# Inputs laid out for their use on the host, and routing weights turned in two pieces, in a fusion layer of eight batches

## The diff under test

The host hands over the tokens, the gate matrix and the weights turned, and joins small inputs in arrays that one transfer loads. The transposes of gates, expert, head and down weights and tokens go, with their copies out of PSUM. The gates are loaded straight into their place, in eight transfers that are issued at once. The 9 routing transposes of a batch become one for each part of the batch (6 and 3 tiles); the rows in memory are now ordered by tile, expert and token, so that each load of routing weights reads three runs of 128 tokens for each partition instead of one run of 384 (or 334). In the last batch VectorE takes every other weighting of the hidden units from GpSimd. The list of turns is another one.

```diff
-        w_rows = nc.dram_tensor("w_rows", (B, NE, TP), F32, kind="Internal").ap()
+        w_rows = nc.dram_tensor("w_rows", (B, NT, NE, P), F32, kind="Internal").ap()
...
+        def load_x(sp, b):
+            for h in range(2):
+                sp.dma_start(x_rows[C * h:C * h + C, :], x[b:b + 1, :, :].rearrange("a c t -> (a c) t")).then_inc(x_in, 16)
+
         def first_loads(sp):
...
-            sp.dma_start(ident[:, :], c_ident).then_inc(p_id, 16)
-            sp.dma_start(xin, x[0:1, :, :, :].rearrange("a o (t p) f -> p (a o t) f", p=P)).then_inc(x_in, 16)
...
+            sp.dma_start(stage, tok_w.rearrange("p (a c) -> p a c", a=2)).then_inc(p_tok, 16)
+            sp.dma_start(flat[:, 0:512], tok_a).then_inc(p_tok, 16)
+            load_x(sp, 0)
+            sp.dma_start(tok_s[:, :], tok_c).then_inc(p_tok_c, 16)
+            sp.dma_start(table_s[:, :], table).then_inc(p_id, 16)
...
         def load_gate(act, t):
-            act.dma_start(gate_rows[t % 4], gamma[t * P:(t + 1) * P, :]).then_inc(p_g[t % 4], 16)
+            act.dma_start(gT[:, t, :], gamma[t * P:(t + 1) * P, :]).then_inc(p_g[t], 16)
...
-        S_NAMES = ["gates"] * (2 * NTI) + ["consts", "heads"] + ["rows"] * 6 + ["down"] * 2 + ["ready"]
+        S_NAMES = ["consts", "heads"] + ["rows"] * 6 + ["ready"]
...
-                parts(dve, (w1_s, w3_s)[j // 3], cs, PS[:, k, 0:cs.stop - cs.start]).then_inc(p_rows, 1)
+                parts(dve, (w1_s, w3_s)[j // 3], cs, wstage[j // 3][:, cs], "setup").then_inc(p_rows, 1)
...
@@ mix_tensor @@
-            for c in range(2):
-                k = xr.next()
-                banks.fill(k, x_cols, upto(x_cols, c + 1))
-                for t in range(4):
-                    m = pe.transpose(PS[:, k, tile(t)], hi_lo_of(hi_lo, 4 * c + t), ident[:, :])
-                m.then_inc(x_turned, 1)
-                yield "turn"
@@ mix_scalar @@
-            act.activation(r(hi_lo[:, 0:NTI, 0, :]), xin, ACT.Copy).then_inc(x_split, 1)
...
-                act.activation(xb[:, half(c)], PS[:, k, :], ACT.Copy).then_inc(x_cols, 1)
+                act.activation(xb[:, half(c)], x_rows[:, half(c)], ACT.Copy).then_inc(x_hi, 1)
@@ mix_vector @@
-            dve.tensor_tensor(r(hi_lo[:, 0:NTI, 1, :]), xin, hi_lo[:, 0:NTI, 0, :], ALU.subtract).then_inc(x_split, 1)
...
+                dve.tensor_tensor(xb[C:P, half(c)], x_rows[C:P, half(c)], f(xb[C:P, half(c)]), ALU.subtract).then_inc(x_lo, 1)
@@ post_tensor @@
+                k = vr.next()
+                banks.fill(k, w_cols, upto(w_cols, part.n + 1))
+                pe.transpose(PS[0:NE * part.m, k, 0:P], flat3(wt[:, part.ts, :]), ident[:, :]).then_inc(w_turned, 1)
                 for c in part.chunks:
-                    k = vr.next()
-                    banks.fill(k, w_cols, upto(w_cols, c + 1))
-                    for t in range(3):
-                        m = pe.transpose(PS[0:NE, k, tile(t)], wt[:, 3 * c + t, :], ident[:, :])
-                    m.then_inc(w_turned, 1)
                     yield "turn"
@@ experts_vector @@
+                    if b == B - 1 and u % 2 == 0 and u:
...
+                        dve.tensor_tensor(hid[0:gv, v % HIDS, 0:wide], ring_y[0:gv, v % 4, 0:wide],
+                                          hid[0:gv, v % HIDS, 0:wide], ALU.mult).then_inc(e_hid_v, 1)
@@ post_sync @@
-                        sp.dma_start(w_rows[b, :, cs], wT[:, cs]).then_inc(w_out[part.n], 16)
+                        sp.dma_start(w_rows[b, part.ts, :, :].rearrange("t e p -> (t e) p"), wT[0:NE * part.m, tile(part.n)])\
+                            .then_inc(w_out[part.n], 16)
@@ experts_sync @@
-                    sp.dma_start(hid[p0:p1, u % HIDS, 0:WIDTH[c]],
-                                 w_rows[b, e:e + 1, c * CW:c * CW + WIDTH[c]].broadcast_to([p1 - p0, WIDTH[c]]))\
+                    sp.dma_start(hid[p0:p1, u % HIDS, :].rearrange("p (t q) -> p t q", t=3),
+                                 w_rows[b, 3 * c:3 * c + 3, e:e + 1, :].rearrange("t e q -> e t q").broadcast_to([p1 - p0, 3, P]))\
                         .then_inc(e_weigh[u % HIDS], 16)
@@ experts_pool @@
-                    if u < NC3 * NG:
+                    if u < NC3 * NG and (b < B - 1 or u % 2 == 0):
@@ the list of turns @@
-            "w1 x2 u1 w1 u1 v2 w1 u2 x1 w1 y2 x1 u1 x1 u1 x1 u1 v1 x1 w1 x2 w1 x1 y1 u1 w1 x1 u2 y1 u1 w1 u5 "
+            "w1 x1 v1 u1 x2 y1 u1 v2 y1 w1 v1 x1 w2 u1 w1 x1 v1 x1 u1 x1 u1 x1 u1 x1 u1 w1 x1 u1 x1 u1 x1 w1 "
...
-        BEHIND = {"x": 0, "u": 20, "y": 76, "v": 75, "w": 61}
+        BEHIND = {"x": 0, "u": 23, "y": 77, "v": 77, "w": 62}
```

More of the change, by code:

```diff
@@ L189, in early_fusion_kernel @@
         PS = ctx.enter_context(nc.psum_tensor("PS", [P, 8, HALF], F32))
[L192 to L195, removed]
+        x_in = sem("x_in", 48)
+        x_hi = sem("x_hi", 2)
+        x_lo = sem("x_lo", 2)
         kq_sum = sem("kq_sum", 4)
@@ L411, in early_fusion_kernel @@
         p_w2_in = sem("p_w2_in")
-        p_g = [sem("p_g%d" % i) for i in range(4)]
+        p_g = [sem("p_g%d" % i) for i in range(NTI)]
         p_set = sem("p_set")
@@ L430, in early_fusion_kernel @@
-        gate_rows = [gates_flat[:, 0:T_IMG], gates_flat[:, T_IMG:2 * T_IMG],
-                     pair_y[:, :, :, :].rearrange("p a t c -> p (a t c)")[:, 0:T_IMG], region[:, 2112:2112 + T_IMG]]
-        stage = hi_lo_u[:, :, :, :].rearrange("p t a c -> p t (a c)")
+        p_ch_s = sem("p_ch_s")
+        COUNT = {"set": 0, "chain": 0, "setup": 0}
+        flat = xv[0:C, :, :].rearrange("p t c -> p (t c)")
+        tok_f, attn_k, tok_o = flat[:, 0:384], flat[:, 384:448], flat[:, 448:512]
+        stage = hi_lo_u[:, :, :, :].rearrange("p t a c -> p (t a c)")[:, 0:P].rearrange("p (a c) -> p a c", a=2)
@@ L433, in early_fusion_kernel @@
         ring_flat = ring_y[:, :, :].rearrange("p a b -> p (a b)")
[L434 to L437, removed]
+        wstage = [ring_flat[:, NG * P * i:NG * P * (i + 1)] for i in range(2)]
         flat_Y = Y[:, :, :].rearrange("p t c -> p (t c)")
-        above_f, qkv_f = flat_Y[:, 0:P], flat_Y[:, P:P + 256]
+        above_f, wo_f, rw_f, qkv_f = (flat_Y[:, a:b] for a, b in ((0, P), (P, P + C), (192, 200), (200, 456)))
@@ L483, in first_loads @@
-            load(ln1_b[:, :], row(ln1_w).broadcast_to([P, C]))
-            load(ln2_b[:, :], row(ln2_w).broadcast_to([P, C]))
+            sp.dma_start(flat_Y[:, 0:328], head).then_inc(p_in, 16)
             for w, dst, loaded in ((w1, wstage[0], p_rows_in[0]), (w3, wstage[1], p_rows_in[1])):
-                rows = w.rearrange("e k c -> (e k) c")
                 for h in range(2):
-                    sp.dma_start(dst[:, 0:NG - 1, h, :], rows[0:(NG - 1) * P, :].rearrange("(g p) c -> p g c", p=P))\
-                        .then_inc(loaded, 16)
-                    sp.dma_start(dst[0:GW[-1], NG - 1, h, :], rows[(NG - 1) * P:FH, :]).then_inc(loaded, 16)
@@ L492, in first_loads @@
-            sp.wait_ge(p_gt, 12)
-            sp.dma_start(w2stage.rearrange("c (e k) -> c e k", e=NE), w2.rearrange("e c k -> c e k")).then_inc(p_w2_in, 16)
+                    sp.dma_start(dst[C * h:C * h + C, 0:FH], w).then_inc(loaded, 16)
+            full = (NG - 1) * P
+            sp.dma_start(w2_s[:, 0:NG - 1, :], w2[0:full, :].rearrange("(g p) c -> p g c", p=P)).then_inc(p_w2_in, 16)
+            sp.dma_start(w2_s[0:GW[-1], NG - 1, :], w2[full:FH, :]).then_inc(p_w2_in, 16)
         def load_gate(act, t):
-            act.dma_start(gate_rows[t % 4], gamma[t * P:(t + 1) * P, :]).then_inc(p_g[t % 4], 16)
+            act.dma_start(gT[:, t, :], gamma[t * P:(t + 1) * P, :]).then_inc(p_g[t], 16)
@@ L508, in first_sets @@
             put(f(side_s[:, :, :]), 0.0)
-            put(qkv_f, 0.0)
+            put(qkv_f[:, P + 96:256], 0.0)
             put(f(xb[:, T_IMG:TP]), 0.0)
@@ L529, in first_products @@
[L529 to L538, removed]
+            k = Lender(banks, "first", 0).next()
+            pe.wait_ge(p_tok, 32)
+            banks.fill(k, p_dv, 1)
+            pe.matmul(PS[:, k, 0:C], tok_f[:, 0:P], tok_o, start=True, stop=True)
@@ new lines, in first_products, with link, parts @@
+            pe.matmul(PS[:, k, C:P], tok_f[:, P:2 * P], attn_k, start=True, stop=True)
+            pe.matmul(PS[:, k, P:P + C], tok_f[:, 256:384], tok_o, start=True, stop=True).then_inc(p_pe, 1)
+        def link(dve, ins, chain="chain"):
+            own = p_ch if chain == "chain" else p_ch_s
+            COUNT[chain] += 1
+            ins.then_inc(own, 1)
+            dve.wait_ge(own, COUNT[chain])
+        def parts(dve, w, cs, src, chain="chain"):
+            link(dve, dve.tensor_copy(w[:, 0, cs], src), chain)
@@ L550, in first_weights @@
-            for w, k in ((tk_s, 1), (tq_s, 0)):
-                for h in range(2):
-                    parts(dve, w, slice(C * h, C * h + C), stage[:, k, 0:C])
+            k = Lent("first", 0).next()
+            dve.wait_ge(p_tok, 32)
+            for w, i in ((tk_s, 1), (tq_s, 0)):
+                for h in range(2):
```

(161 more changed lines are left out.)

186 lines of the change are left out of this document (34 added, 152 removed), and 14 rows, old and new, of the table TURNS_OF_A_BATCH.

## The program it belongs to

```python
q, k, v = x @ Wq + bq, x @ Wk + bk, x @ Wv + bv
y = (gamma * (q @ k.T)) @ v @ Wo + bo            # gamma: 1024 x 1024, the same for all batches
h = concat(where(y >= 0, y, a * y), txt)         # 1101 tokens
n = layernorm(h)
h = h + softmax((n @ aWq.T) @ (n @ aWk.T).T / 8) @ n
x = layernorm(h)
z = x + causal_attention(rmsnorm(x, ln1)) @ wo.T # 4 heads, 2 key heads, rotary
flat = rmsnorm(z, ln2)
w = top-2 of softmax(flat @ router.T), normalised, 0 elsewhere  # 1101 x 8
out = sum over e of w[:, e] * ((silu(flat @ w1[e].T) * (flat @ w3[e].T)) @ w2[e].T)
result = h + z + out                             # 8 experts of 170 hidden units
```

## Where the time went without the edit

| what | before |
|---|---|
| median of 3 runs (lowest to highest) | 1391.33 us (1387.99 to 1393.51) |
| profiled execution: own time; span in the trace | 1390.31 us; 1388.6 us |
| busy in the span: TensorE, its weight loads | 91%, 67% |
| busy in the span: VectorE, ScalarE, GpSimd | 69%, 52%, 44% |
| TensorE busy, 0 to 30, 30 to 60, 60 to 90 us | 11.2, 28.5, 16.0 us |
| TensorE busy, 200 to 360 us | 153.7 us of 160 us, granted clock 1.00 |
| TensorE busy, 1330 to 1360, 1360 to 1389 us | 22.2, 18.6 us |
| DMA queue of SyncE | 64120 packets, 55.17 MB |

### Profiler output for the unedited kernel

The page is one execution under the profiler, slowest core; times in us unless marked ns, Lnnn a source line. Parts: engine busy times, 40 slices in busy tenths (PEclk is TensorE's granted clock), DMA queues, the critical chain, the costliest instruction groups (busy, mean ns, idle before and its releaser), DMA issues.

```text
span 1388.6 us, 22776 instructions
## 1 busy us (share of the span) xinstructions
PE 1264.9 (91%) x8011; PEld 924.0 (67%) x8011; DVE 951.5 (69%) x2107; ACT 726.4 (52%) x1456; POOL 606.5 (44%) x624
## 2 busy tenths in 40 slices
PE   4686989899998999999999999999999999998876
PEld 3464657676776767676776767677676767666554
DVE  2444766796759867697658967597668967598253
ACT  3333356554665456554656456564656446552642
POOL 1601441466217651457216662367315652262244
PEclk9988999999999999999999999999999999999998
DMA  5100000320013100230012200230002200130032
GB/s 163 36 0 9 1 1 1 82 89 14 10 36 96 54 9 1 76 92 18 9 36 85 64 9 1 59 99 27 9 20 91 75 9 1 47 105 26 9 100 83
DMA packets 65384, 60.81 MB, mean 44 GB/s; under 512 B 30456, under 2 KB 64184, under 8 KB 65272
## 3 DMA queue, kind: packets, MB, share of 16 engines
q1 hardware_dynamic: 64120, 55.17, 13.9%
q10 hardware_dynamic: 1152, 4.19, 0.9%
HBM read 56.79 MB, written 2.55 MB: 43 GB/s over the span
## 4 chain that ended last, share of the span: by engine, by line
PE 63%; DVE 13%; issue 7%; ACT 6%; POOL 5%; DMA 4%; SPq 2%; POOLq 0%; DVEq 0%; ACTq 0%
PE PS L698 13%; PE PS L699 11%; PE PS L1326 6%; PE PS L1382 6%; PE PS L1364 5%; PE PS L837 4%; PE PS L759 4%; PE PS L1469 4%; PE PS L693 4%; DMA ring_y<-w_rows 3%; DVE ring_y L1820 2%; DVE nmp_y L1618 2%; ACT ring_y L1519 2%; POOL ring_y L1931 2%; DVE region L1169 2%
## 5 line engine op out<-in xcount | busy, mean ns | idle before, releaser
L1931 POOL TENSOR_TENSOR ring_y<-ring_y 128x384 f32<-128x384 f32 (+3 forms) x264 | 271.8, 1045 | 202.6 <-DVE ring_y L1820 139.6
L1519 ACT ACTIVATE ring_y<-PS 128x668 f32<-128x668 f32 (+5 forms) x288 | 182.2, 669 | 88.5 <-PE PS L1364 87.8
L1584 ACT ACTIVATE ring_y<-PS 128x384 f32<-128x384 f32 (+3 forms) x264 | 124.2, 476 | 147.0 <-PE PS L699 140.1
L1279 POOL TENSOR_TENSOR ring<-ring,gT 128x512 f32<-128x512 f32 x128 | 162.8, 1291 | 84.9 <-ACT ring L912 84.2
L1618 DVE TENSOR_REDUCE nmp_y<-PS 128x2 f32<-128x736 f32 (+4 forms) x176 | 168.9, 990 | 40.6 <-PE PS L1331 21.7
L698 PE MATMUL PS<-fT,w_s 128*128 128x384 f32 (+2 forms) x528 | 184.9, 352 | 1.2 <-DVE ring_y L1820 0.8
L699 PE MATMUL PS<-fT,w_s 128*128 128x384 f32 (+2 forms) x528 | 173.7, 331 | 0.0
L1820 DVE TENSOR_TENSOR ring_y<-PS,ring_y 128x384 f32<-128x384 f32 (+3 forms) x264 | 136.8, 530 | 38.8 <-ACT ring_y L1584 35.2
L1326 PE MATMUL PS<-kT,qT 128*128 128x368 f32 (+5 forms) x480 | 144.0, 380 | 10.3 <-DVE ring_y L1820 5.5
L1364 PE MATMUL PS<-qT,kT 128*128 128x334 f32 (+2 forms) x576 | 138.0, 333 | 5.3 <-ACT ring_y L1519 3.3
L698 PE MATMUL PS<-qa,ka 128*128 128x384 f32 (+2 forms) x344 | 133.9, 391 | 1.2 <-ACT qb L941 0.6
(11 more groups left out here) (239 smaller groups left out, 2593.8 us busy)
## 6 DMA issues: line engine op xcount, KB each, us to landing
ring_y<-w_rows SPq DMA_DIRECT2D x48, 192.0 KB
ring_y<-w_rows SPq DMA_DIRECT2D x24, 167.0 KB
ring_y<-w_rows SPq DMA_DIRECT2D x16, 189.0 KB
ring_y<-w_rows SPq DMA_DIRECT2D x16, 186.0 KB
ring_y<-w_rows SPq DMA_DIRECT2D x16, 135.0 KB
ring_y<-w_rows SPq DMA_DIRECT2D x16, 132.0 KB
ring_y<-w_rows SPq DMA_DIRECT2D x16, 129.0 KB
qp<-in_L_tok_d_gamma_batched ACTq DMA_DIRECT2D x4, 512.0 KB, 4.4
```

The costliest lines, as they stand in the source:

```text
L1279: pool.tensor_tensor(ring[:, n % 6, :], ring[:, n % 6, :], gT[:, n % NTI, half(n // NTI)], ALU.mult)\
L1519: act.activation(heads_of(u // 2)[0:key, :, p, keep:WIDTH[c]], PS[0:key, k:k + 2, keep:WIDTH[c]], ACT.Exp, scale=HD ** -0.5).then_inc(bx_e ...
L1584: act.activation(ring_y[0:GW[g], u % 4, 0:wide], PS[0:GW[g], k, 0:wide], ACT.Silu).then_inc(e_silu, 1)
L1931: pool.tensor_tensor(hid[0:gw, u % HIDS, 0:wide], ring_y[0:gw, u % 4, 0:wide], hid[0:gw, u % HIDS, 0:wide], ALU.mult)\
```

## Expected

The prediction took TensorE to bound the kernel from about 200 us on. Start 17, batches 15 and tail 3 us made 35 us less: 1391 - 35 = 1356 us, range 1336 to 1376 us.

## Timing with the edit

The edit cost 4.0% of the run time.

The changed kernel takes 1445.76 us (median of 4 runs, 1440.71 to 1451.48) against 1389.66 us of the kernel before: 56.1 us more, a ratio of 1.0401 with a 95% interval of 1.0353 to 1.045. The profiled execution took 1447.69 us, its span is 1446.0 us.

The account below looks back on a forecast made before the run.

Parts of the forecast that it names:

- the start: Set-up and first batch: fewer, larger loads and no set-up transposes in the mixing, 11 + 6 = 17 us less.
- the batches: Seven batches that follow one another: 2.4 us less TensorE work per batch, counted as 15 us less.
- the tail: Last batch's experts: VectorE taking half of GpSimd's weighting, set against three pieces per partition in each load, 3 us less.
- The rival sentence: Tail waits of 18.6 us and each batch's first load double: some 74 us more, 1430 us; slower had chance 0.05.
- The saving on TensorE: Each batch: token transposes (1.2 us) go, routing transposes fall from 1.5 to 0.3 us, 2.4 us less TensorE work.
- Its first part: Front of the start: tokens and weights there by about 8 us, scores beginning near 15 instead of 26.42 us, 11 us less.
- The second part: First batch's mixing: without set-up transposes, paced by GpSimd's gating of 20.4 us, 25 instead of 31 us, 6 us less.

## Afterwards

### Why the prediction was wrong

The prediction gave 1356 us (35 us less); the kernel takes 1445.76 us (56 us more). It named the cause that decided, but as an unlikely rival, and with another working than the traces show. Term by term: the start, forecast at 17 us less, gave nothing that can be seen; the batches, forecast at 15 us less, took 28.7 us more over six of them and 8.1 us more over the next; the tail, forecast at 3 us less, took 20.6 us more.

**The main cause is the three-piece loads of routing weights.** Each load of weights for 128 hidden units moves three runs of 512 bytes for each partition instead of one of 1536. With this alone undone the kernel takes 1414.98 us instead of 1445.76 us; with this alone put into the kernel before, it takes 1427.4 us instead of 1389.76 us. GpSimd's waits for these loads between 200 and 1300 us are 2.5 us before, 55.8 us after, 13.5 us with one run back and 64.6 us with three runs in the kernel before. TensorE waits behind GpSimd: 8.8 us before, 41.3 us after, 20.8 us with one run back. With three runs in the kernel before it is 16.6 us, about half of what its batches lose; the trace does not name the rest.

**The step that failed first** is the tail's sum: "I put the two against each other and count 3 us less". VectorE's help and the larger number of pieces were set equal with no row for either. The tail became 20.6 us longer. In its chain the waits for loads grew only from 26.2 to 29.1 us; the commands with which SyncE issues the loads grew from 8.7 to 25.4 us, and were back at 8.3 us with one run. VectorE's share is worth nothing measurable (with one run the kernel takes 25.2 us more than the kernel before with it, 24.5 us more without), since the tail before waited for data and not for GpSimd's own time: the loads of 10.44 and 8.13 us in the chain said so. Easing an engine that waits for a transfer brought nothing.

**The steady batches were left out of that step.** The prediction let the loads act in the tail only. With one run back a batch takes 160.3 us instead of 163.1 us, so 17 us of what the three runs cost lie in six steady batches, and 14 us in the tail. The rival sentence, loads that double, came to 1430 us; it was given 5% beside a chance of 90% for the gain. That it came within 16 us of the measured time is in part luck: the tail's loads did not double, the issues between them grew. It also rested on a wrong row: the 7.3 us in front of GpSimd's first weighting of a batch were taken for a load, but the trace calls them issue, that is, it shows no wait there, and their longest is 7.3 us in the changed kernel too. What grew were waits that hardly showed before (2.5 us), which fits loads that had landed just in time. How much time they had to spare no row of before told, since they show no landing time for these loads, and a price left open on the chain should have widened the range to both sides.

**The saving on TensorE**, 2.4 us of transposes for each batch on the engine that bounds the kernel, was right as a count of matmuls and wrong as busy time. Fifteen matmuls for each batch went (the two routing transposes that stayed took 0.6 us, not 0.3 us), but over five full batches TensorE was busy for 762.7 us before, for 765.1 us in the changed kernel, and for 760.5 us with one run, the old list of turns, the old columns and half of the token load: at best 0.5 us less for each batch. Why so little was saved is not shown. In that last kernel a batch took 160.2 us instead of 158.3 us. One new wait is named there: the transposes had stood between VectorE's split of the tokens and its use, and without them TensorE waits for that split, 9.1 us between 200 and 1300 us. With the changed kernel's own list of turns no such wait is named.

**The start** was to give 17 us and gave nothing by the first store of routing weights (242.43 us, 242.48 us before). Its first part came out in kind and smaller. The row at 26.42 us, which the prediction called the first product of scores, is the first projection of the tokens; it began at 21.29 us, 5.1 us earlier, not 11 us. The tokens were taken up only at 16.40 us, while the eight gate transfers moved at the same time (240 GB/s in the first 30 us), and VectorE's split of tokens and first weights then lay in front of the projection. The second part failed: the mixing, expected at 25 us instead of 31 us, lost 4.1 of the 5.1 us that the front had won. GpSimd's 16 gatings, put at 20.4 us (16 times 1.29 us is 20.6 us), took 22.5 us. VectorE now splits the set-up weights from SBUF while GpSimd gates, and both get slower; from the groups by line and shape of the changed kernel, VectorE between 30 and 60 us and GpSimd between 15 and 60 us (busy us, mean ns):

```profile
L487 DVE CAST w_s<-ring_y 128x512 fp32r<-128x512 f32 x4 | 4.9, 1228 | 0.0
...
L487 DVE CAST side_s<-Y 128x8 fp32r<-128x8 f32 x1 | 1.2, 1249 | 0.0
```

```profile
L1148 POOL TENSOR_TENSOR ring<-ring,gT 128x512 f32<-128x512 f32 x16 | 22.5, 1438 | 24.9 <-ACT ring L780 24.9
```

The cast of 128x512 took 682 ns from PSUM before; the gating took 1301 ns. And TensorE, without its transposes, was busy for 19.7 us between 30 and 60 us instead of 28.5 us, at a mean granted clock of 0.83 instead of 1.00, and 0.68 instead of 0.77 in the 30 us after; the mixing's own products took 790 ns instead of 604 ns. That these two together ate the 4 us is read from the trace and was not tried by a run.

**What adds up:** of the 56.1 us, 30.9 us go with the three runs. Of the other 25.2 us, putting back the old list of turns takes 7.2 us, the old columns of the third chunk 2.5 us and half of the token load 1.9 us, each reckoned against the kernel before run beside it (25.2, 18.0, 15.4 and 13.5 us over it in turn). The last two steps are not clear of the intervals one by one. 13.5 us stay open; the batches, at 160.2 us instead of 158.3 us, hold 11 us of them.

### What to carry to other kernels

A change that saves transposes by another order in memory moves its price to whoever reads that order: count the runs of every later load before the transposes saved, above all for a load that is repeated 432 times. Look for the price in the commands that issue the loads as well as in the loads. Look which wait ends last in front of the engine that is to be eased; if it is a transfer, neither a faster nor a second engine helps. And compare work taken from a busy engine over full batches: a stretch of fixed length holds less of a longer batch, and shows a saving that is none.

### What the runs showed of the hardware that was not expected

Three runs cost on the issuing side too. SyncE's commands from the changed kernel's timeline (start, length, command):

```profile
735.39 0.31 SPq L1731 DMA_DIRECT2D w_rows<-hi_lo_y  x1
736.85 8.71 SPq L1750 DMA_DIRECT2D ring_y<-w_rows  x10
```

with one run back, and in the kernel before:

```profile
725.08 0.31 SPq L1733 DMA_DIRECT2D w_rows<-hi_lo_y  x1
726.55 4.07 SPq L1753 DMA_DIRECT2D ring_y<-w_rows  x10
```

```profile
719.96 4.51 SPq L1866 DMA_DIRECT2D ring_y<-w_rows  x10
...
1330.00:1360.00 30.00, 22.22 (x122) 16.20 (x120) 17.53 (x42) 13.44 (x25) 18.72 (x20) 1.00 0.41 128
```

The first ten loads of a batch took SyncE 8.71 us instead of 4.07 us (4.51 us before), and the longest single issue 5.08 us instead of 1.91 us, with the DMA engines busy for less than half of the time on their mean: in the tail 97 GB/s at a share of 0.38 between 1380 and 1410 us, where the kernel before moved 128 GB/s at 0.41 between 1330 and 1360 us. That is 16 instead of 20 GB/s for each busy engine of the 16. With three runs put into the kernel before it was 15 GB/s (95 GB/s at 0.40 between 1345 and 1375 us). The Trainium skill, DMA: Bandwidth & Descriptors, section Specifications, gives 512 bytes as the least transfer for line rate; these runs are of just 512 bytes and moved a fifth less for each busy engine than runs of 1536 bytes, so here the measurement differs and decides. In the tail's chain the longer time stands with SyncE's issues and not with the loads behind them. An issue is not slow by the size of its own load: the first of the last batch, for 192 KB, took 0.38 us and the fourth, for 126 KB, 4.72 us. That points to the loads before it; whether their slower runs hold it up, or the making of their three times as many pieces, was not told apart.

A VectorE cast of only 128x8 took 1249 ns in the set-up, about as long as one gating on GpSimd (1438 ns), while one of 128x128 shortly before, with GpSimd not yet at work, took 0.23 us. The same cast of 128x512 from SBUF took 0.41 us where GpSimd stood idle (36.63 to 37.10 us) and 1.50 us beside its next gating:

```profile
36.58 0.41 DVE L487 CAST w_s<-ring_y 128x512 fp32r<-128x512 f32 x1
...
37.63 1.50 DVE L487 CAST w_s<-ring_y 128x512 fp32r<-128x512 f32 x1
```

The Trainium skill, SBUF — State Buffer, section SBUF: two separate sides, says that VectorE, in a mode that takes two ports or with two inputs in SBUF, shares a pair of ports with GpSimd, and that the one that starts first holds it for its whole instruction while the other waits; the trace agrees, with a cast's time set by its neighbour and not by its size.

The eight gate transfers of 512 KB issued at once landed after 10.9 us in the median; before, with four issued at the start and four later, the medians by target were 4.4 to 7.5 us.
